# Layer 2 of a four-layer network: rows of z kept in token order and gathered per block, instead of scattered into expert slots

**Trace summary.** How to read it: one execution, slowest core, us unless ns; L and a number is a source line. 1 busy time by engine, 2 the same in 40 slices (tenths; PEclk the granted TensorE clock), 3 DMA queues, 4 the chain that set the end, 5 groups by cost and what they waited for, 6 DMA issues and landing times.

```text
span 1755.7 us, 20006 instructions
## 1 busy us (share of the span) xinstructions
PE 1529.4 (87%) x6574; PEld 989.4 (56%) x6574; DVE 1135.0 (65%) x1806; ACT 990.8 (56%) x1314; POOL 334.5 (19%) x251
## 2 busy tenths in 40 slices
PE   5666578899985999997559999789999999999997
PEld 2222234444443666664524444378888888888886
DVE  7899589899996999996828787945322222222222
ACT  6765588889994989996327787834311211211210
POOL 0000011111210000000524242552221331331311
PEclk9999798899997999999869999989999999999999
DMA  7764632312102543331965454581000100100001
GB/s 278 270 227 163 235 126 82 102 60 73 60 31 74 180 150 102 109 127 41 387 229 167 147 183 141 170 278 43 12 27 34 36 3 34 37 3 34 1 23 74
DMA packets 100808, 199.82 MB, mean 114 GB/s; under 512 B 11492, under 2 KB 28388, under 8 KB 96996
## 3 DMA queue, kind: packets, MB, share of 16 engines
q1 hardware_dynamic: 95012, 180.72, 30.3%
q0 software_dynamic: 5120, 16.78, 2.8%
q10 hardware_dynamic: 576, 1.05, 0.2%
HBM read 139.79 MB, written 58.72 MB: 113 GB/s over the span
## 4 chain that ended last, share of the span: by engine, by line
PE 45%; POOL 2%; DVE 2%; issue 2%; DMA 1%; ACT 1%; SPq 0%; DVEq 0%; POOLq 0%; ACTq 0%
PE ffn_po L2506 10%; PE ffn_pg L2487 10%; PE ffn_pu L2487 10%; PE moe_psum L1918 7%; PE moe_psum L1939 3%; PE ffn_po L1613 2%; POOL tokens_by_slot L2123 1%; PE ffn_po L1600 1%; PE moe_psum L1906 1%; DVE x L2576 1%; DMA in_part<-expert_out,moe_source 0%; PE moe_psum L1929 0%; DVE x L1646 0%; PE moe_psum L1874 0%; DMA moe_zr<-ratio 0%
## 5 line engine op out<-in xcount | busy, mean ns | idle before, releaser
L2409 ACT ACTIVATE up_front<-ffn_pg,ffn_gate_chunk 128x512 f32<-128x512 f32 x64 | 44.1, 689 | 320.7 <-PE ffn_pg L2487 271.7
L2566 DVE SCALAR_TENSOR_TENSOR up_front<-ffn_pu,ffn_up_scale,up_front 128x512 f32<-128x512 f32 x64 | 48.1, 751 | 231.5 <-PE ffn_pu L2487 231.5
L2576 DVE SCALAR_TENSOR_TENSOR x<-ffn_po,ffn_out_scale,x 128x512 f32<-128x512 f32 x128 | 87.2, 745 | 148.1 <-PE ffn_po L2506 148.1
L2460 POOL TENSOR_TENSOR ffn_hl<-up_front,ffn_hh 128x512 fp32r<-128x512 f32 x64 | 82.7, 1294 | 396.6 <-ACT ffn_hh L2416 396.5
L961 POOL TENSOR_TENSOR l_rr<-l_rr,constants 128x1 f32<-128x1 f32 x32 | 28.8, 901 | 483.6 <-DVE l_rr L988 483.6
L2506 PE MATMUL ffn_po<-ffn_hh,ffn_wh 128*128 128x512 f32 x256 | 101.3, 396 | 4.2 <-DVE x L2576 2.9
L2487 PE MATMUL ffn_pg<-zhi,ffn_wh 128*128 128x512 f32 x256 | 101.5, 396 | 0.5
L2487 PE MATMUL ffn_pu<-zhi,ffn_wh 128*128 128x512 f32 x256 | 100.8, 394 | 0.0
L2506 PE MATMUL ffn_po<-ffn_hh,ffn_wl 128*128 128x512 f32 x256 | 100.6, 393 | 0.0
L2487 PE MATMUL ffn_pg<-zhi,ffn_wl 128*128 128x512 f32 x256 | 100.4, 392 | 0.0
L2487 PE MATMUL ffn_pu<-zhi,ffn_wl 128*128 128x512 f32 x256 | 100.4, 392 | 0.0
(11 more groups left out here) (351 smaller groups left out, 4098.1 us busy)
## 6 DMA issues: line engine op xcount, KB each, us to landing
wkv_k<-in_fside SPq DMA_DIRECT2D x64, 256.0 KB, 4.0
ratio<-wkv_fn SPq DMA_DIRECT2D x64, 256.0 KB, 2.3
wkv_ek<-exp_k SPq DMA_DIRECT2D x48, 256.0 KB, 3.1
wkv_ekv<-exp_k_times_v SPq DMA_DIRECT2D x48, 256.0 KB, 4.0
moe_zt<-tokens_by_slot SPq DMA_DIRECT2D x39, 256.0 KB, 2.9
expert_out<-moe_eo SPq DMA_DIRECT2D x39, 256.0 KB, 2.0
up_front<-in_gated SPq DMA_DIRECT2D x8, 1024.0 KB, 5.0
x<-in_x SPq DMA_DIRECT2D x4, 1024.0 KB, 8.0
```

The costliest lines, as they stand in the source:

```text
L2409: eng.activation(hf[t], p_g[t][:, :], ACT.Silu, scale=scale).then_inc(*E(f"silu{t}").inc)
L2460: eng.tensor_tensor(hl[t][slot % 2][:, :], hf[t], hh[t][slot % 2][:, :].bitcast(F32), ALU.subtract).then_inc(*E(f"hl{t}").inc)
L2566: eng.scalar_tensor_tensor(hf[t], p_u[t][:, :], scale, hf[t], ALU.mult, ALU.mult).then_inc(*E(f"h{t}").inc)
L2576: last = eng.scalar_tensor_tensor(x[:, o, :], p_o[:, o, :], out_s[:, o:o + 1], x[:, o, :], ALU.mult, ALU.add)
```

**Starting point.**

| what | value |
|---|---|
| median of 3 runs | 1758.97 us (1756.54 to 1759.94) |
| profiled execution, its own time | 1757.67 us |
| its span in the trace | 1755.7 us |
| busy share: PE, DVE, ACT, POOL | 87%, 65%, 56%, 19% |
| mean granted TensorE clock | 0.953 |

**Computes.**

```python
def _L2_ffn_ref(hidden_states, W_gate, w_gate_proj, w_up_proj, w_down_proj):
    TOP_K = 2
    B, S, D = hidden_states.shape
    identity = hidden_states
    x = hidden_states.reshape(-1, D)
    scores = jax.nn.softmax(x @ W_gate.T, axis=-1)
    topk_w, topk_i = jax.lax.top_k(scores, TOP_K)
    topk_w = topk_w / jnp.sum(topk_w, axis=-1, keepdims=True)
    g = jax.nn.silu(jnp.einsum('td,edh->teh', x, w_gate_proj))
    u = jnp.einsum('td,edh->teh', x, w_up_proj)
    eo = jnp.einsum('teh,ehd->ted', g * u, w_down_proj)
    sel = jnp.take_along_axis(eo, topk_i[:, :, None], axis=1)
    y = jnp.sum(sel * topk_w[:, :, None].astype(eo.dtype), axis=1)
    return y.reshape(B, S, D) + identity
...
    x = x + _L2_ffn_ref(_L2_cond_ref(x, ...), ...)
    x = x + _L3_ffn_ref(_L3_cond_ref(x, ...), ...)
```

**Patch.** Rows of z are stored once, in token order (rows_of_z, 2048 x 512), by plain transfers. From each token's slot, one_hot makes two one-hot rows, one for the block of the slot and one for its row, the first multiplied by the token's number; PE multiplies them (tokens_in_slots) into the token of every slot, and a second product with a placing matrix (tokens_of_blocks) puts the lists of the used blocks side by side. GpSimd gathers each block's 128 rows by one column of that list, with an indirect transfer, in the same queue as its WKV products. Scatter, zero rows and pads are gone; x_plus_z moves behind the tables; the constants come in two transfers, after the first four loads of ratio; the number of block buffers goes from three to four.

```diff
-    ZRS, GATES, ROWS, ZTS, ZCS, HS, OUTS = UNITS, 4, 3 * TPB, 3, 3, 3, 3
+    ZRS, GATES, ROWS, ZTS, ZCS, HS, OUTS = UNITS, 4, 7, 4, 3, 3, 3
...
@@ sync
+            def store_row(i):
+                eng.wait_ge(*E("zrow").at(i))
+                eng.dma_start(d["z_rows"][ds(i * P, P), :], zrow[i % ROWS][:, :]).then_inc(*row_sent[i % ROWS].inc)
...
-            for dst, src in ((turn[:, :, P:], d["router"].rearrange("p (k e) -> p k e", k=CT)), (before[:, :], d["before"]),
-                             (index[:, :], d["index"].to_broadcast([P, EXPERTS])), (lane[:, :], d["lane"])):
-                eng.dma_start(dst, src).then_inc(*const_in.inc)
-            start.load_scales(eng)
-            eng.wait_ge(*E("zero").at(0))
-            for n in range(UNITS):
+            for n in range(CT):
                 load_ratio(n)
-            eng.dma_start(d["by_slot"][ds(SPARE_ROWS, P), :], zero[:, :]).then_inc(*spare_set.inc)
+            eng.dma_start(turn[:, :, :].rearrange("p k n -> p (k n)"), d["turn"]).then_inc(*const_in.inc)
+            eng.dma_start(consts[:, :], d["route"]).then_inc(*const_in.inc)
+            for n in range(CT, UNITS):
+                load_ratio(n)
             for k in range(CT // 2):
                 load_up(k)
-            eng.wait_ge(*E("slots").at(BATCH - 2))
-            for m in range(DOWN_PIECES):
+            for i in range(TILES - TPB):
+                store_row(i)
+            for m in range(DOWN_PIECES // 2):
+                load_down(m)
+            for i in range(TILES - TPB, TILES):
+                store_row(i)
+            for m in range(DOWN_PIECES // 2, DOWN_PIECES):
                 load_down(m)
...
-            for k in range(0, EXPERTS, 2):
-                pad(eng, k)
-            eng.wait_ge(*table_in.at(0))
-            first_rows = [row_of(n) for n in range(2)]
-            first_set_over(eng)
+            start.load_scales(eng)
+            eng.wait_ge(*E("x_plus_z").at(UNITS - 1))
             for j in range(TURNS + 2):
-                for n in block_of(j, 1, 3):
-                    load_block(n)
...
@@ tensor
+            def tokens_in_slots(b):
+                eng.wait_ge(*E("hot").at(b))
+                if b == BATCH - 2:
+                    eng.wait_ge(*E("zrow").at(TILES - 1))
+                for m in range(2 * TPB):
+                    last = eng.matmul(p_slots[b], hot_block[b % 2][:, m, :], hot_row[b % 2][:, m, :].rearrange("p (a n) -> p a n", a=2),
+                                      start=m == 0, stop=m == 2 * TPB - 1)
+                last.then_inc(*E("in_slots").inc)
+
+            def tokens_of_blocks():
+                eng.wait_ge(*E("place").at(0))
+                for b in range(BATCH):
+                    eng.wait_ge(*E("in_slot").at(b))
+                    last = eng.matmul(p_list, in_slot[:, b, :], place[:, :], start=b == 0, stop=b == BATCH - 1)
+                last.then_inc(*E("listed").inc)
...
@@ gpsimd
-            for b in range(BATCH):
-                scatter(b)
-            first_set_over(eng)
-            for j in range(TURNS + 0):
-                for u in unit(j, 0, 0):
+            def gather_block(j):
+                if j >= ZTS:
+                    eng.wait_ge(*E("cols_of_z").at(j - ZTS))
+                at = bass.IndirectOffsetOnAxis(ap=token_list[:, j:j + 1], axis=0)
+                eng.indirect_dma_start(zt[j % ZTS][:, :], None, d["z_rows"], at).then_inc(*block_in[j % ZTS].inc)
+
+            rows_stored(eng)
+            eng.wait_ge(*E("token_list").at(0))
+            for j in range(TURNS + 1):
+                for n in block_of(j, 1, 3):
+                    gather_block(n)
+                for n in block_of(j, 1, 4):
+                    gather_block(n)
+                for n in block_of(j, 0, 0):
+                    gather_block(n)
+                for n in block_of(j, 0, 1):
+                    gather_block(n)
+                for n in block_of(j, 0, 2):
+                    gather_block(n)
+                for u in unit(j, 1, 0):
                     w.products(eng, u, u % w.slots)
...
@@ vector
+            def one_hot(b):
+                link = lambda ins: links(eng, ins, links.n)
+                eng.wait_ge(*E("slots").at(b))
+                block = of_batch(slot_block, b)
+                link(eng.tensor_scalar(block, of_batch(slot, b), 1.0 / P, -0.49609375, ALU.mult, ALU.add))
+                link(eng.tensor_scalar(block, block, ROUND, -ROUND, ALU.add, ALU.add))
+                link(eng.scalar_tensor_tensor(of_batch(slot_row, b), block, -float(P), of_batch(slot, b), ALU.mult, ALU.add))
+                if b >= 2:
+                    eng.wait_ge(*E("in_slots").at(b - 2))
                 for k in range(2):
...
+                    for t in range(TPB):
+                        i, m = b * TPB + t, k * TPB + t
+                        eng.tensor_scalar(hot_block[b % 2][:, m, :], number16[:, :], slot_block[:, k, i:i + 1], token[:, i:i + 1], ALU.is_equal, ALU.mult)
+                        last = eng.tensor_scalar(hot_row[b % 2][:, m, :], number16[:, :], slot_row[:, k, i:i + 1], None, ALU.is_equal)
+                last.then_inc(*E("hot").inc)
...
-                else:
-                    for n in range((b - 2) * CT, (b - 2) * CT + CT):
-                        x_plus_z(n)
+                if b >= 1:
+                    one_hot(b - 1)
                 slots(b)
...
+            one_hot(BATCH - 1)
             tables()
             weights_apart()
+            take_list()
             sources()
-            for n in range(2 * CT, UNITS):
+            for n in range(UNITS):
                 x_plus_z(n)
-            first_set_over(eng)
+            eng.wait_ge(*E("x_plus_z").at(UNITS - 1))
             w.set_ends(eng)
```

More of the change, by code:

```diff
@@ L34 @@
 NB = 2 * TOK // P + EXPERTS - 1
-SLOTS_OF_EXPERT = TOK + P
-SPARE_ROWS = EXPERTS * SLOTS_OF_EXPERT
 WCOL = 2 * EXP_H
+ROUTE_CONSTANTS = (("before", P), ("number", P), ("index", EXPERTS), ("lane", 1), ("token", TILES), ("of_expert", EXPERTS), ("block_of_expert", 1))
+ROUTE_COLS = sum(width for _, width in ROUTE_CONSTANTS)
 EPS = 1e-5
@@ L1701, in experts @@
     TURNS = -(-NB // TURN)
-    chain = Chain(core, "rt_chain", 10)
+    chain = Chain(core, "rt_chain", 2 * TPB + 1)
     links = Chain(core, "rt_links", 1)
@@ L1710, in experts @@
         turn = core.sb(s, "rt_turn", [P, CT, P + EXPERTS], F32)
-        before = core.sb(s, "rt_before", [P, P], F32)
-        index, lane = core.sb(s, "rt_index", [P, EXPERTS], F32), core.sb(s, "rt_lane", [P, 1], F32)
+        consts = core.sb(s, "rt_consts", [P, ROUTE_COLS], F32)
+        columns_of, at = {}, 0
+        for name, width in ROUTE_CONSTANTS:
+            columns_of[name], at = consts[:, at:at + width], at + width
+        before, number, index, lane = (columns_of[n] for n in ("before", "number", "index", "lane"))
+        token, of_expert, block_of_expert = (columns_of[n] for n in ("token", "of_expert", "block_of_expert"))
+        number16 = core.sb(s, "rt_number16", [P, P], F16)
         first_slot = core.sb(s, "rt_first_slot", [P, EXPERTS], F32)
@@ L1716, in experts @@
         top = core.sb(s, "rt_top", [P, TILES, EXPERTS], F32)
-        picked, mask = small("picked", 8), [small(f"mask{p}_", 8) for p in range(2)]
+        picked = core.sb(s, "rt_picked", [P, 2, TPB, EXPERTS], F32)
+        of_batch_sum, mask = core.sb(s, "rt_of_batch", [P, EXPERTS], F32), [small(f"mask{p}_", 8) for p in range(2)]
         apart = core.sb(s, "rt_apart", [P, TILES], F32)
-        chosen = [core.sb(s, f"rt_chosen{k}", [P, TILES, EXPERTS], F32) for k in range(2)]
-        moved = core.sb(s, "rt_moved", [P, TILES, EXPERTS], F32)
+        chosen, moved = (core.sb(s, f"rt_{n}", [P, 2, TILES, EXPERTS], F32) for n in ("chosen", "moved"))
         so_far = [core.sb(s, f"rt_so_far{b}", [P, EXPERTS], F32) for b in range(BATCH + 1)]
         weight, source = c["moe_weight"], c["moe_source"]
-        slot = [core.sb(s, f"rt_slot{k}", [P, TILES], U32) for k in range(2)]
+        slot, slot_block, slot_row, there = (core.sb(s, f"rt_{n}", [P, 2, TILES], F32) for n in ("slot", "slot_block", "slot_row", "there"))
         shift_of = core.sb(s, "rt_shift_of", [P, EXPERTS], F32)
[L1725 to L1730, removed]
+        count, ends, passed = (core.sb(s, f"rt_{n}", [P, EXPERTS], F32) for n in ("count", "ends", "passed"))
+        spans, of_own = (core.sb(s, f"rt_{n}", [P, 2, EXPERTS], F32) for n in ("spans", "of_own"))
+        own, used = core.sb(s, "rt_own", [P, 2], F32), core.sb(s, "rt_used", [P, 1], F32)
+        starts, blocks = spans[:, 0, :], spans[:, 1, :]
+        in_slot, place = core.sb(s, "rt_in_slot", [P, BATCH, P], F32), core.sb(s, "rt_place", [P, NB], F32)
+        token_list = core.sb(s, "rt_token_list", [P, NB], U32)
+        expert_f, expert_i = core.sb(s, "rt_expert_f", [P, 1], F32), core.sb(s, "rt_expert_i", [P, 1], mybir.dt.int32)
+        table = core.sb(s, "rt_table", [1, NB], mybir.dt.int32)
```

(102 more changed lines are left out.)

74 lines of the change are left out of this document (21 added, 53 removed).

**Forecast.** GpSimd's scatter queue was taken to set the experts' start, with PE busy from there to the experts' end. An earlier start gains 12 us, late gathers cost 4: 8 us, from 1759 to 1751 us, range 1742 to 1763.

**Effect.** The edit hardly moved the run time (-0.18%).

| what | before | after |
|---|---|---|
| median, 20 runs each | 1758.23 us (1755.47 to 1762.67) | 1754.98 us (1749.71 to 1758.03) |
| profiled execution, its own time | 1757.67 us | 1751.99 us |
| its span in the trace | 1755.7 us | 1750.0 us |
| busy share: PE, DVE, ACT, POOL | 87%, 65%, 56%, 19% | 88%, 65%, 57%, 19% |
| mean granted TensorE clock | 0.953 | 0.954 |

The ratio of after to before is 0.9982, 95% interval 0.9974 to 0.9989: faster by 3.25 us, where 8 us were forecast.

A forecast was written before the change was run, and what follows sets the result against it.

The forecast's parts named there:

- GpSimd's scatters set the start of the experts before: End of routing: GpSimd's scatters run from 857.6 to 889.3 us; landing 5.2 and load 2.7 us put PE's start at 898 us.
- the 12 us that the forecast had left after its new chain: Start of the experts' blocks on PE: 886 us instead of about 898 us, 12 us gained.
- VectorE's table 5.5 us later: Expert table on DVE (VectorE), end of routing: ready at about 877.5 us instead of 872.0 us.
- the chain on VectorE ends last: End of routing: with scatter, pads and load gone, DVE's chain is the one that ends last.
- the price of a one-hot batch, 3.9 us: Routing on DVE: sixteen operations of some 0.2 us and three chained ones, 3.9 us per batch; four batches add 15.6 us.
- the 5 us that merged operations and earlier loads of ratio were to take off: Routing on DVE: merged operations and earlier ratio loads save about 5 us, beside 5 us of x_plus_z leaving the loop.
- Table to list 2.5 us, list to first block 6 us: End of routing: table at 877.5, place, product and list at 880 us; first gather's issue and landing 6 us, start at 886.
- Sixteen additions of z to x cost nothing: DVE at the experts' start: x_plus_z, 0.61 us each, end at about 891 us, before PE needs DVE's first product; no charge.
- 4 us for late gathers in eight turns: Expert stage: gathers share GpSimd's queue with WKV products; 0.5 us charged per turn over eight turns, 4 us.
- 12 - 4 = 8: Whole kernel: 12 us gained at the start less 4 us for gathers is 8 us, from 1759 to 1751 us.
- the forecast's other side: Strongest case against: eight first gathers 2 us late each, 16 us, and one-hot chain 10 us longer: 1773 us; slower 0.14.
- From the start of the experts to the end: Expert stage: PE is busy all the time to the experts' end, so an earlier start reaches the kernel's end.

**Why the prediction was only partly right.**

The direction was right and the range held the time, but of the 8 us forecast 3.25 us came. The main cause: the routing's chain on VectorE, up to its table of experts, grew by 15.4 us instead of the 5.5 us that the sum gave it, and so took back most of what the missing scatter had freed. With the making of the token list left out, so that each block gathers a fixed list of rows, the first block of the experts came 13.4 us earlier than before; with it, 3.2 us. About 5 us of the difference are not the list's own work: a copy of rows waited for a store that stood behind large loads, and with the first four row stores issued ahead of these loads the first block came 5.0 us earlier.

- **GpSimd's scatters set the start of the experts before.** Right: with scatter and list both left out, so that the gathers wait only for the rows to be stored, the first block came 13.4 us earlier, more than the 12 us that the forecast had left after its new chain.
- **VectorE's table 5.5 us later.** This is the step that failed: it came 15.4 us later on a common clock. That the chain on VectorE ends last was right, and so was the price of a one-hot batch, 3.9 us (3.7 us measured, from 879.13 to 882.82 us in the chain of waits); writing each one-hot row twice moved the first block by 12.5 us for 13 us added. What the sum set beside these four batches was wrong.
  - Left out altogether: row buffers fell from twelve to seven (the one-hot rows take the room of four of them), and the rows now leave by the queue that loads the up weights. ACT's eighth copy of rows waited 3.53 us for a store that stood behind 4 MB of loads; PE idled, its granted clock fell from 1.00 to 0.50, and two batches took 15.1 and 10.8 us where one takes 6.9 us. With the first four stores issued ahead of those loads the first block came 5.0 us earlier (6.5 us counted from the first batch), and the kernel took 1747.58 us.
  - Too large: the 5 us that merged operations and earlier loads of ratio were to take off; about 1.7 us came. The loads gave nothing: VectorE's first logits came 16.2 us behind the last copy of layer 1 in both kernels, since its first operation now waits for the table of constants, which is loaded behind four of the ratio loads. Merged operations shortened the way from the count to the table from 3.0 to 1.8 us and the last batch by some 0.5 us; the first batch took 6.9 us as before.
  - Not mentioned, and small: the one-hot products stand in PE's list between the products that make rows. Even with those four stores issued first PE waited 2.18 us for a one-hot row in the middle of a batch, and its clock then was 0.50 from 861.94 to 866.10 us. But in that run the table came 8.7 us later than in the kernel before, counted from the first batch, and VectorE's terms as measured give 8.1 us (14.8 for the one-hot rows, less 5.0 for the additions that left the loop, less 1.7).
- **Table to list 2.5 us, list to first block 6 us.** Nearly: 3.3 us from the table (888.8 us) to the list (892.1 us), 4.4 us from there to the first block (896.4 us), and 1.56 us more on PE for the second.
- **Sixteen additions of z to x cost nothing.** Right for the experts: the additions end at 903.1 us, later than the 891 us forecast, and VectorE's next product waits another 1.85 us for ACT.
- **4 us for late gathers in eight turns.** Too much: PE was busy for 60.00 of 60 us in the expert stage, and after the second block it never waited for a gather. This error hid a part of the other: start and turns together were 12 - 4 = 8, and are 3.2 - 0.5 = 2.7, so the two errors partly cancelled in the time. Of the forecast's other side, a chain 10 us longer and gathers 16 us late, the first half came and the second did not.
- **From the start of the experts to the end.** Right: the last down product of the experts came 2.7 us earlier, and the kernel was 3.25 us faster.

**What to carry to other kernels.**

When a change moves work from one engine's queue to another's, count a saving only where the trace shows the chain waiting for it, and look at which buffers shrink to make room for the new work. A store that frees a buffer belongs ahead of the large loads of its queue that nobody needs yet: that reordering alone brought more here (5.0 us at the first block) than the whole change had (3.2 us). A short wait of PE also costs what the lower clock takes from the work behind it: the same six small products of the routing took 0.81 us at a clock of 1.00 and 1.43 us at 0.50, behind the wait.

**What the runs showed of the hardware.**

A small store came as late as the loads ahead of it in its queue. In the changed kernel the first row store, 256 KB, was issued at 844.17 us and let the copy go on at 855.53 us, 11.4 us later, behind two loads of 2 MB issued at 838.34 us; with the list left out the same wait shows as 11.13 us. With the first four stores issued ahead of the two loads these four landed in 2.0 to 3.0 us, and the next four, now behind the loads, in 10.3 to 10.7 us. The Trainium skill says in "DMA: Bandwidth & Descriptors", section "Queues, rings and completion order", that on each DMA engine the descriptors of a ring are consumed in ring order; the trace agrees, with these times.

The issue of a gather on GpSimd, 0.95 us as a rule, took 8.00 us in one run. VectorE's timeline in that run, with the list left out, the first four row stores issued ahead of the up weights and eleven row buffers:

```profile
874.70 9.71 DVE L2141 TENSOR_TENSOR x<-x,moe_zr 128x512 f32<-128x512 f32 x16
884.48 0.06 DVE L463 MEMSET wkv_bd<- 128x1 f32 x1
```

The gather began at 877.43 us, inside the sixteen additions, and ended at 885.43 us, 1.0 us after the last of them (884.41 us). With seven row buffers and all else as in that run one took 4.00 us and ended 0.8 us after the same additions. The Trainium skill ("SBUF — State Buffer", section "SBUF: two separate sides") has VectorE and GpSimd share one pair of ports under an exclusive lock, which an operation of VectorE with two inputs in SBUF can hold against a GpSimd operation that reads SBUF, for one whole instruction. That both gathers ended just behind the additions fits such a lock, but one addition takes 0.61 us, and the 8.00 us reach across about eleven of them. And in the changed kernel four gathers went out in 0.95 us each inside the same additions, so the lock alone does not say when a gather is caught; that was not tried, and the cause of the 8.00 us is open.
